# A scan-and-feed-forward layer on eight cores: time-step sums one projection earlier, waits by bank, splits moved to VectorE's tail, a later token load

## The chip, the cores and the metric

One Trainium2 chip, all 8 of its cores. Every core runs the same program on its own 256 tokens (and the tokens before them). The metric is the device time in microseconds of the slowest core; lower is better. Two dies hold four cores each.

## The reference

```
x = u                                    # (1, 2048, 512), float32
# Mamba-2-like mixer
zxbcdt = layernorm(x) @ in_proj_w.T      # z 1024, xBC 1280, dt 64
xBC = silu(causal_conv4(xBC) + conv_b);  xs, B, C = split(xBC)
dt  = softplus(dt_raw + dt_bias);        A = -exp(A_log)
y   = chunked_scan(xs, dt, A, B, C) + xs * D        # 64 heads, state 128
y   = y * silu(z)
y   = y * rsqrt(mean(y*y) + eps) * norm_weight
x   = x + y @ out_proj_w.T
# feed-forward between Walsh-Hadamard transforms
h   = fwht(layernorm(x) * SU_ug)
h   = silu(h @ W_gate.T * s_gate) * (h @ W_up.T * s_up)
x   = x + fwht(h * SU_dp) @ W_down.T * s_down
```

All inputs and outputs are float32. Products that need full precision are made of split parts: a value is written as a rounded high part and a low part (value minus high part), and each product is three matmuls (high by high, low by high, high by low).

## The kernel before, in words

Each core needs the scan's state at the start of its own 256 tokens, so it also computes over the 1792 tokens before them. The first half of the program (`scan_phase`) runs in this order:

1. **Opening.** Layernorm statistics of the own tokens (group 0), their transposes, and 11 projections (`project_own`, one weight tile of 128 columns each: the time step, C, B and eight tiles of x), then eight tiles of z (`project_z`).
2. **Four blocks of earlier tokens** (512, 512, 512, 256), b = 0 to 3. In each, TensorE runs ten projections (`project(b, i)`, i = 0 to 9: time step, B, eight tiles of x) of 12 matmuls each, L1303 to L1305. Between them lie other pieces of work at places that are written out by hand: in block 0 the scan over the own tokens; in every block the transposes and state products of the block before (`rows`, `add_rows`, at the places `ROWS_AT`), the transposes of the normalised tokens of the block two ahead (`transpose_norm`, at `NORM_AT`), the first eight tiles of the rotated down-weights (`rotate`, at `ROT_AT`), and `decay_sums`, the suffix sums of the time steps, after the projection `AFTER_SUM[b]`.
3. **Tail.** Rows and state products of the last block, the product of the state with C, the gate.

Then all engines meet at a barrier, and the second half (`out_phase`) does the output projection and the feed-forward. The change doesn't touch it.

Each engine has its own program, in a fixed order, and engines meet only at semaphores. What matters around the change:

- **PSUM banks.** Projections alternate between the two halves of `pj`. A projection waits (`free_bank`) until the user two turns before has been evacuated. `decay_sums` and `dt_rows` each take one turn, so `AFTER_SUM` also says which bank each later projection gets. `t_ps` is shared by the rotations and by some of the transposes; `s_ps` and `x_ps` serve the other transposes and `rows`.
- **ScalarE (ACT)** rounds weights to their high part (`high_weights`), evacuates each projection in two copies (`evacuate_own` L694/L695, `evacuate` L716/L717), rounds the transposed tokens (`high_part` L686), and applies silu and exp, each of which may need a table load.
- **VectorE (DVE)** makes low parts of tokens (`low_part` L974), runs three convolution steps per tile (`taps` L989, in pairs of tiles), the softplus of the time step (`start_dt`, then `finish_dt`, L1006 to L1044), weighs rows (`weigh` L1064), sums the state (`add_state` L1071), and takes layernorm statistics (`norm`, L959 and L964).
- **GpSimd (POOL)** makes low parts of the weights in the opening (`low_weights` L497), reciprocal roots (`root`), copies of the three halo columns, and low parts of the output weights during block 3 (`low_out` L612).
- **SyncE (SP)** issues nearly all loads, in one queue: `load_u(1)`, a token load of 1 MB for block 0, stands after the fourth of 11 weight loads of 256 KB.

In the opening GpSimd's program reads: root(0), low_weights(1), (2), (3), root(1), low_weights(4) to (10). A root(g) waits for the statistics norm(g) of VectorE. In VectorE's program norm(1) stands before the own softplus and before all own convolutions.

## Time and profile before

| | |
|---|---|
| time of the kernel, median of 3 runs | 396.81 us (395.58 to 396.90) |
| the profiled execution's own time | 398.6 us |
| span of its slowest core (core 6) | 396.8 us |
| spans of the other cores | 390.4 to 396.6 us |
| TensorE busy | 338.6 us (85% of the span) |
| VectorE busy | 262.5 us (66%) |
| ScalarE busy | 210.9 us (53%) |
| GpSimd busy | 144.7 us (36%) |
| DMA | 36.38 MB, mean 92 GB/s |

The span is the time from the first to the last instruction of a core; the execution's own time lies 1.8 us above it. Busy shares are averages over stages with different limits, so what a stage is worth is read from where TensorE stands still in it and what ends each wait. Times in the rows are microseconds from the span's start; core 6 is shown.

### The profile page before, as it was taken

How to read it: one execution, taken by the hardware profiler on the slowest of the kernel's cores; microseconds unless marked ns; L12 is line 12 of the kernel's file. 1: busy time of each engine (PE TensorE's matmuls, PEld its weight loads, DVE VectorE, ACT ScalarE, POOL GpSimd, SP SyncE). 2: the span in 40 equal slices, each digit the busy share in tenths (PEclk: the TensorE clock that was granted, in tenths of full speed). 3: DMA queues.
4: the chain of work that ended last, by engine and by line, in shares of the span. 5: the costliest groups of instructions: out<-in, count | busy, mean ns of one | idle time of the engine just before them, and what ended most of it. 6: DMA issues, size and time to landing. Idle time of an engine off the chain costs nothing. (4 is left out here: it accounts for less than half of the span.)

```text
span 396.8 us, 5838 instructions; the slowest of 8 cores (390.4 to 396.8 us)
## 1 busy us (share of the span) xinstructions
PE 338.6 (85%) x2044; PEld 272.3 (69%) x2044; DVE 262.5 (66%) x451; ACT 210.9 (53%) x388; POOL 144.7 (36%) x180
## 2 busy tenths in 40 slices
PE   0668988998999895989999789955779999999994
PEld 0557876686867673756777567645456599999993
DVE  2489993597979675685689946695566455444424
ACT  1356657972727562368634675364054665566531
POOL 3558231355542311102253206233202257555640
PEclk9979998999999897899999899977989998999999
DMA  7995212000015100001110331070056557454201
GB/s 159 310 312 126 68 24 58 6 7 2 7 32 181 29 0 15 12 2 53 53 55 1 136 144 40 28 212 0 0 171 228 188 212 236 161 161 124 63 0 53
DMA packets 22788, 36.38 MB, mean 92 GB/s; under 512 B 4840, under 2 KB 6120, under 8 KB 22760
## 3 DMA queue, kind: packets, MB, share of 16 engines
q1 hardware_dynamic: 20888, 34.68, 27.2%
q0 software_dynamic: 1872, 1.34, 2.1%
q8 instruction: 16, 0.26, 0.3%
q14 instruction: 12, 0.10, 0.1%
HBM read 31.89 MB, written 4.92 MB: 93 GB/s over the span
## 5 line engine op out<-in xcount | busy, mean ns | idle before, releaser
L1303 PE MATMUL pj<-xt_hi,w_hi 128*128 128x512 f32 (+4 forms) x204 | 83.0, 407 | 9.9 <-ACT even_blocks L695 4.5
L1305 PE MATMUL pj<-xt_hi,w_lo 128*128 128x512 f32 (+4 forms) x204 | 74.4, 365 | 0.0
L1304 PE MATMUL pj<-xt_lo,w_hi 128*128 128x512 f32 (+4 forms) x204 | 74.3, 364 | 0.0
L1303 PEld LDWEIGHTS pj<-xt_hi,w_hi 128*128 128x128 f32 (+1 forms) x204 | 40.6, 199 | 21.4 <-issue 11.8
L989 DVE SCALAR_TENSOR_TENSOR even_blocks<-raw,scan_vectors,even_blocks 128x256 f32<-128x256 f32 (+1 forms) x84 | 51.9, 682 | 2.6 <-ACT even_blocks L717 2.4
L1304 PEld LDWEIGHTS pj<-xt_lo,w_hi 128*128 128x128 f32 (+1 forms) x204 | 40.7, 200 | 8.1 <-issue 3.5
L1305 PEld LDWEIGHTS pj<-xt_hi,w_lo 128*128 128x128 f32 (+1 forms) x204 | 40.4, 198 | 6.2 <-issue 0.4
L716 ACT ACTIVATE raw<-pj 128x512 f32<-128x512 f32 (+1 forms) x36 | 19.6, 544 | 45.1 <-PE pj L1305 45.0
L989 DVE SCALAR_TENSOR_TENSOR odd_blocks<-raw,scan_vectors,odd_blocks 128x512 f32<-128x512 f32 x54 | 41.1, 820 | 0.9 <-ACT odd_blocks L717 0.7
L1996 PE MATMUL gu_ps<-xt_hi,gu_w_hi 128*128 128x256 f32 x128 | 36.6, 286 | 0.9 <-DVE xt_lo L1899 0.9
L512 POOL COPY halo<-raw 128x3 f32<-128x3 f32 x27 | 8.3, 308 | 78.0 <-ACT even_blocks L717 40.4
L1998 PE MATMUL gu_ps<-xt_hi,gu_w_lo 128*128 128x256 f32 x128 | 36.6, 286 | 0.0
L1997 PE MATMUL gu_ps<-xt_lo,gu_w_hi 128*128 128x256 f32 x128 | 36.5, 285 | 0.0
L1727 POOL TENSOR_TENSOR gu_w_lo<-gu_w_raw,gu_w_hi 128x512 fp32r<-128x512 f32 x16 | 21.4, 1342 | 31.4 <-ACT gu_w_hi L1762 30.8
L1064 DVE TENSOR_TENSOR x_weighted<-x_ps,decay_to_end 128x1024 f32<-128x1024 f32 x13 | 15.9, 1222 | 20.0 <-PE x_ps L1401 19.9
L1908 DVE SCALAR_TENSOR_TENSOR z<-gu_ps,ffn_vectors,z 128x256 f32<-128x256 f32 x16 | 7.7, 484 | 31.4 <-ACT z L1817 31.4
L1415 PE MATMUL st_ps<-x_weighted,b_rows 128*128 128x512 f32 x56 | 26.5, 598 | 1.2 <-DVE x_weighted L1064 1.0
L1996 PEld LDWEIGHTS gu_ps<-xt_hi,gu_w_hi 128*128 128x128 f32 x128 | 25.0, 195 | 1.7 <-DVE xt_lo L1899 1.1
L1997 PEld LDWEIGHTS gu_ps<-xt_lo,gu_w_hi 128*128 128x128 f32 x128 | 25.0, 195 | 0.5
L1998 PEld LDWEIGHTS gu_ps<-xt_hi,gu_w_lo 128*128 128x128 f32 x128 | 25.0, 195 | 0.0
L506 POOL COPY raw<-halo 128x3 f32<-128x3 f32 x36 | 15.7, 439 | 21.7 <-DVE odd_blocks L989 15.6
L1733 POOL TENSOR_TENSOR w_lo<-dn_w_raw,w_hi 128x512 fp32r<-128x512 f32 x16 | 21.2, 1324 | 5.0 <-ACT w_hi L1771 5.0
(257 smaller groups left out, 774.3 us busy)
## 6 DMA issues: line engine op xcount, KB each, us to landing
gu_w_raw<-in_w_gate SPq DMA_DIRECT2D x16, 256.0 KB, 3.4
gu_w_raw<-in_w_up SPq DMA_DIRECT2D x16, 256.0 KB, 3.9
dn_w_raw<-rotated_dram SPq DMA_DIRECT2D x16, 256.0 KB, 2.7
u_tiles<-in_u SPq DMA_DIRECT2D x3, 1024.0 KB, 13.9
odd_blocks<-in_w_in SPq DMA_DIRECT2D x10, 256.0 KB, 12.5
rotated<-in_w_down SPq DMA_DIRECT2D x8, 256.0 KB, 2.8
rotated_dram<-rotated SPq DMA_DIRECT2D x8, 256.0 KB, 2.0
u_tiles<-in_w_out SPq DMA_DIRECT2D x2, 1024.0 KB, 7.6
```

The costliest lines, as they stand in the source:

```text
L716: nc.scalar.activation(raw[:, ci % NSL, HALO:HALO + size], src[:, 0:size], ACT.Copy)
L989: ins = nc.vector.scalar_tensor_tensor(acc, raw[:, ci % NSL, k:k + size], cw[:, t, k:k + 1], acc, ALU.mult, ALU.add)
L1064: nc.vector.tensor_tensor(heads(xw[n % 2]), heads(src[:]), ew[b % 2][:, 1 + s, :].unsqueeze(2).broadcast_to([P, NH, HD]), ALU.mult).then_i ...
L1303: nc.tensor.matmul(dst, hi_w[:, k, 0:m], hi[:, k], start=(k == 0), stop=False)
L1304: nc.tensor.matmul(dst, hi_w[:, k, 0:m], lo[:, k], start=False, stop=False)
L1305: ins = nc.tensor.matmul(dst, lo_w[:, k, 0:m], hi[:, k], start=False, stop=(k == KD - 1))
L1415: ins = nc.tensor.matmul(st_mem[:, h * 512:(h + 1) * 512], b_rows[n % 2][:], xw[n % 2][:, h * 512:(h + 1) * 512], start=(s == 0), stop=(s ...
L1727: nc.gpsimd.tensor_tensor(wgu_lo[:, r, 1], gu_raw[:, e % GU_RAW, 1], r32(wgu_hi[:, r, 1]), ALU.subtract).then_inc(u_lo, 1)
L1733: nc.gpsimd.tensor_tensor(wd_lo[:, n % DRING], dn_raw[:, n % DN_RAW], r32(wd_hi[:, n % DRING]), ALU.subtract)\
L1996: nc.tensor.matmul(dst, wgu_hi[:, r, half, k, :], xh_hi[:, k, :], start=(k == 0), stop=False)
L1997: nc.tensor.matmul(dst, wgu_hi[:, r, half, k, :], xh_lo[:, k, :], start=False, stop=False)
L1998: ins = nc.tensor.matmul(dst, wgu_lo[:, r, half, k, :], xh_hi[:, k, :], start=False, stop=(k == KD - 1))
```

## The change

- `AFTER_SUM` goes from (9, 9, 9, 8) to (9, 8, 8, 8): in blocks 1 and 2 the sums of the time steps are made after projection 8, not after projection 9. ScalarE's exp of them then stands before its evacuation of tile 8.
- To have its input ready, `finish_dt` on VectorE moves up: in blocks 1 and 2 from the start of step 7 into step 6, behind weigh and low_part and ahead of the convolution of tiles 4 and 5; in block 3 from the start of step 7 to the start of step 6.
- Waits by bank: `rotate`, which writes `t_ps`, waits only for the low parts of those transposes that used `t_ps`, no longer for those of (1, 5) and (1, 7), which used `s_ps`. The last transposes of block 3's tokens (g = 3, k = 3) wait only for the first of them. `copy_z(q)` waits for its own two tiles of z instead of all eight.
- The low parts of the output weights (`low_out`, eight subtractions of 128x512) leave GpSimd, where they stood in block 3, and go to VectorE: two after `add_state(2)`, three after the last weigh, one after `add_state(3)`, and two among the last gate products.
- The token load `load_u(1)` is issued after the seventh weight load, not after the fourth. `root(1)` moves behind low_weights(7) on GpSimd, and `norm(1)` behind conv_own(1) on VectorE.

```diff
-AFTER_DT, AFTER_SUM = 2, (9, 9, 9, 8)
+AFTER_DT, AFTER_SUM = 2, (9, 8, 8, 8)
@@ sync
-                if p == 3:
+                if p == 6:
                     load_u(1)
@@ gpsimd
                 low_weights(p)
-                if p == 3:
+                if p == 7:
                     root(1)
...
-                    if b == NBK - 1 and i:
-                        low_out(i - 1)
@@ scalar
             def copy_z(q):
-                act.wait_ge(z_done, TI)
+                act.wait_ge(z_done, 2 * q + 2)
@@ vector
-            norm(1)
             dve.wait_ge(o_u, 1)
             start_softplus(w2, w3, w4)
             conv_own(0)
             conv_own(1)
+            norm(1)
             conv_own(2)
...
                 for i in range(2, NB + 1):
-                    if i == 7:
+                    if b == NBK - 1 and i == 6:
                         finish_dt(b)
                     if (b, i) in ROWS_AT:
                         weigh(b - 1, ROWS_AT[b, i])
                     if (b, i) in NORM_AT:
                         low_part(b + 2, NORM_AT[b, i])
+                    if (b, i) in ((1, 6), (2, 6)):
+                        finish_dt(b)
...
             add_state(b - 1)
+            low_out(0)
+            low_out(1)
             weigh(b, 0)
             weigh(b, 1)
+            low_out(2)
+            low_out(3)
+            low_out(4)
             add_state(b)
+            low_out(5)
             for q in range(TI // 2):
+                if q >= 2:
+                    low_out(4 + q)
@@ tensor
+                elif g == 3 and k == 3:
+                    pe.wait_ge(xt_lo_done, g * KD + 1)
                 elif g:
                     pe.wait_ge(xt_lo_done, g * KD + k)
...
-                pe.wait_ge(xt_lo_done, KD * 3 + sum(slot <= (b, i) for slot in NORM_AT))
+                drained = [(slot[0] - 1) * KD + k + 1 for slot, k in NORM_AT.items() if slot <= (b, i) and slot not in ((1, 5), (1, 7))]
+                pe.wait_ge(xt_lo_done, KD * 3 + max(drained))
```

## Rows read from the trace of the kernel before

**Rows 1.** TensorE's waits: releaser, total us, times, longest us.
```profile
PE pj L1370 <- DVE d_a L1044: 4.8, 2, 4.2
PE pj L1303 <- ACT even_blocks L695: 4.5, 4, 2.3
PE t_ps L1297 <- DVE xt_lo L974: 4.3, 1, 4.3
PE s_ps L1399 <- ACT even_blocks L734: 4.1, 1, 4.1
...
PE pj L1303 <- ACT z L747: 2.3, 1, 2.3
```

**Rows 2.** Timeline of the opening, TensorE and ScalarE: start, duration, line, count, idle before.
```profile
42.34 0.60 PE L1281 MATMUL t_ps<-ident,u_tiles 128*128 128x128 f32 x4
...
22.07 0.63 ACT L667 ACTIVATE w_hi<-odd_blocks 128x512 fp32r<-128x512 f32 x1 [3.32 <-DMA odd_blocks<-in_w_in]
...
57.42 2.52 ACT L729 ACTIVATE even_blocks<-even_blocks 128x256 f32<-128x256 f32 x3
```

**Rows 3.** Timeline of the opening, VectorE and GpSimd.
```profile
21.43 2.47 DVE L959 BATCH_NORM_STATS2 stats<-u_tiles 128x6 f32<-128x512 f32 x4 [1.00 <-DMA u_tiles<-in_u]
...
24.27 0.23 POOL L486 TENSOR_SCALAR var_eps<-mean_var 128x4 f32<-128x4 f32 x1 [4.13 <-DVE mean_var L964]
...
26.21 5.78 POOL L497 TENSOR_TENSOR w_lo<-odd_blocks,w_hi 128x512 fp32r<-128x512 f32 x4
```

**Rows 4.** One line's instructions, L989 from 28 to 44 us: durations ns min/median/max.
```profile
L989 DVE SCALAR_TENSOR_TENSOR even_blocks<-raw,scan_vectors,even_blocks x24: 471/475/1596, 28.0 to 43.3; 128x256 f32<-128x256 f32 x24
```

**Rows 5.** Timeline of block 1, TensorE.
```profile
154.81 2.04 PE L1297 MATMUL t_ps<-rotated,tile_hadamard 128*128 128x512 f32 x2 [4.26 <-DVE xt_lo L974]
...
161.40 0.27 PE L1399 MATMUL s_ps<-ident,odd_blocks 128*128 128x128 f32 x1
...
172.18 0.33 PE L1399 MATMUL s_ps<-ident,odd_blocks 128*128 128x128 f32 x1 [1.96 <-DVE xt_lo L974]
```

**Rows 6.** Stretches of TensorE: from:to, us, busy (count), granted clock, DMA share, GB/s.
```profile
154.80:161.20 6.40, 6.39 (x14) 0.52 0.11 41
```

**Rows 7.** Timeline of block 1, VectorE.
```profile
153.97 0.69 DVE L974 TENSOR_TENSOR xt_lo<-s_ps,xt_hi 128x512 fp32r<-128x512 f32 x1
...
162.58 1.23 DVE L1064 TENSOR_TENSOR x_weighted<-x_ps,decay_to_end 128x1024 f32<-128x1024 f32 x1 [7.92 <-PE x_ps L1401]
...
167.70 0.28 DVE L1006 TENSOR_SCALAR dt_work<-dt_work 128x256 f32<-128x256 f32 x1
...
171.10 0.42 DVE L1044 TENSOR_TENSOR d_a<-dt_work,scan_vectors 128x256 f32<-128x256 f32 x1
```

**Rows 8.** Timeline at the border of blocks 2 and 3, TensorE.
```profile
232.65 0.39 PE L1303 MATMUL pj<-xt_hi,w_hi 128*128 128x256 f32 x1 [1.06 <-ACT decay_to_end L819]
```

**Rows 9.** Timeline of block 3's end, TensorE.
```profile
265.57 1.01 PE L1370 MATMUL pj<-d_a,later 128*128 128x192 f32 x2 [4.19 <-DVE d_a L1044]
...
274.12 0.48 PE L1399 MATMUL s_ps<-ident,even_blocks 128*128 128x128 f32 x1 [4.12 <-ACT even_blocks L734]
```

**Rows 10.** Timeline of block 3's end, ScalarE.
```profile
263.03 1.28 ACT L819 ACT_TABLE_LOAD   x1
...
267.37 0.33 ACT L819 ACTIVATE decay_to_end<-pj 128x192 f32<-128x192 f32 x1 [3.05 <-PE pj L1372]
...
270.03 0.39 ACT L716 ACTIVATE raw<-pj 128x256 f32<-128x256 f32 x1 [2.33 <-PE pj L1305]
```

**Rows 11.** Timeline of block 3's end and the tail, VectorE and GpSimd.
```profile
256.38 1.23 DVE L1064 TENSOR_TENSOR x_weighted<-x_ps,decay_to_end 128x1024 f32<-128x1024 f32 x1 [3.12 <-PE x_ps L1401]
...
274.95 1.93 POOL L598 TENSOR_TENSOR state<-state,decay_to_end 128x1024 f32<-128x1024 f32 x1 [2.22 <-DVE state L1071]
...
281.38 1.22 DVE L1071 TENSOR_TENSOR state<-st_ps,state 128x1024 f32<-128x1024 f32 x1 [2.43 <-PE st_ps L1415]
...
286.28 1.35 DVE L1255 TENSOR_TENSOR y<-y,z 128x512 f32<-128x512 f32 x1
```

More of the change, by code:

```diff
@@ L607, in gate @@
                 nc.gpsimd.tensor_tensor(v, v, g, ALU.mult).then_inc(y_gated, 1)
-            def low_out(t):
-                pool.wait_ge(o_hi, t + 1)
-                n = out_slot(t)
-                nc.gpsimd.tensor_tensor(w_lo[:, n].rearrange("p k m -> p (k m)"), o_raw[:, t, :],
-                                        r32(w_hi[:, n]).rearrange("p k m -> p (k m)"), ALU.subtract).then_inc(o_lo, 1)
             head(0, 0)
@@ L1124, in own_state, with low_out @@
                     nc.vector.tensor_tensor(state[:], x_ps[:], state[:], ALU.add).then_inc(state_done, 1)
+            def low_out(t):
+                dve.wait_ge(o_hi, t + 1)
+                n = out_slot(t)
+                nc.vector.tensor_tensor(w_lo[:, n].rearrange("p k m -> p (k m)"), o_raw[:, t, :],
+                                        r32(w_hi[:, n]).rearrange("p k m -> p (k m)"), ALU.subtract).then_inc(o_lo, 1)
             norm(0)
```

## The prediction, made before the changed kernel ran

> **What bounds the kernel now.** I read TensorE's waits first, because it is busy for most of the span, and then the timelines around the long ones. The first half of the program is a line of projections on TensorE that stops at a few places, and the waits name them [rows 1]: 4.3 us before a rotation for VectorE's low part, 4.2 before the time-step sums of block 3 for VectorE's `d_a`, 4.1 before the last rows for ScalarE's silu, 4.5 in four pieces in the opening for evacuations, and 2.3 behind z. Where TensorE stands still, the releasing engine is on the path, and where it doesn't, the others are covered. So each edit is priced by when TensorE may go on. Two more things are to be seen. After a stop of four microseconds TensorE runs on at half of its full clock for a while: from 154.8 to 161.2 us the granted clock is 0.52 [rows 6], the lower of its two levels, 1.2 GHz. And VectorE and GpSimd disturb each other: the same convolution step takes 0.47 us, and up to 1.60 us while GpSimd is subtracting weights [rows 4].
>
> **The opening (later token load, norm and root moved).** ScalarE waits 3.32 us for the fifth weight tile, until 22.07 [rows 2], and VectorE has the 1 MB of tokens at 21.43 [rows 3]. With the tokens behind three more weight loads, that tile should come when the token load's 3.3 us (1 MB at the roughly 310 GB/s of that stretch, an estimate from when VectorE and ScalarE were released) is taken out: about 18.8. The evacuations then wait no more for a DMA. VectorE has been free since 20.43 (21.43 less its 1.00 idle), so the own softplus starts near 20.9. It took 3.9 us (from the end of the norm, 24.1, to the first convolution step, 28.0 [rows 3, 4]), so it ends at 24.8. The first pair of convolutions, against GpSimd's subtractions, takes 4.5 us (six steps of 0.47, of which one or two meet a subtraction at 1.1 more each; the bounds are 2.8 with none and 9.6 with all [rows 4]): 29.3. The second pair, with GpSimd idle, takes 2.4 to 2.8: 31.8. The moved norm takes 2.7 (21.43 to 24.1): 34.5.
>
> GpSimd is a queue too. Behind low_weights(7) it now stands at root(1) until that norm is done, and low_weights(8), (9), (10) stand behind it. The root takes 1.94 (24.27 to 26.21 [rows 3]), some 0.5 more beside the convolutions, and a low part 1.45 (5.78 for four): projection 8 can start at 34.5 + 2.4 + 1.4 = 38.3. TensorE will have come there by about 31.3, since projections 3 to 7 no longer wait long, so this is a new stop of 7 us, after which I expect the half clock. A projection of 12 matmuls of 512 columns took 5.5 us at half clock (about 155.9 to 161.4 [rows 5, 6]); of 260 columns that makes 2.8, and 1.4 at full. Two nearly at half and one at full: 2.8 + 2.2 + 1.4 = 6.4, and the transposes behind the last own projection start at 44.7 instead of 42.34 [rows 2]. I take **+2.3 us**; bounds -0.5 (the convolutions meet no subtraction, which brings projection 8 forward by 1.7 to 36.6, the clock stays, and GpSimd's two further low parts pace the rest) and +4 (all three at half, and one more pair of steps blocked).
>
> Of z: `copy_z` by bank is priced at nothing. TensorE's 2.3 us wait there [rows 1] ends with ScalarE's copy, but ScalarE is in three silus from 57.42 to 59.9 [rows 2], which lie ahead of the copy in its program, and the last z product is done before that. The cover is ScalarE's own queue; were it gone, up to 2.3 could be gained.
>
> **Block 1 (waits by bank).** The rotation at (1, 5) waits 4.26 us, until VectorE's low part of transposes in `s_ps` is done (153.97 + 0.69) [rows 5, 7]. It writes `t_ps`, whose low part is long done. So it goes at 150.5, and the projection behind it starts at 151.0 and takes 2.8 at full clock instead of 5.5: it ends at 153.9. The rows of step 6 come next, and they do need that low part, at 154.7. They started at 161.40, so **-6.7 us**, and a stop of 0.8 stays. From there VectorE sets the pace: after weigh (which sat idle 7.92 us for these rows [rows 7]) it has the convolution and finish_dt, in the old or the new order, 163.7 to 171.5, and then the low part for which the rows of step 8 wait (172.18, idle 1.96 [rows 5]). The swap of finish_dt (3.8 us, 167.70 to 171.52 [rows 7]) and the convolution leaves their sum as it is, so this stop stays and the gain is carried whole. Bound: -4.3 if the half clock comes anyway. What the swap makes late is the convolution of tiles 4 and 5, by 3.8; the evacuation of tile 8, which needs the raw slot of tile 4, comes some 9 us after it, so nothing waits. The changed wait of the last transposes is free: the rows just ahead of them wait for the same low part.
>
> In block 1 the sums and projection 9 only swap places. ScalarE's exp now comes ahead of tile 8's evacuation and keeps its one table load, so 0. In **block 2** the same stop at step 8 stays (VectorE's order swaps there too). At the border to block 3, projection 1 waits 1.06 for that exp [rows 8]; with the exp done before the last evacuation it doesn't, and ScalarE's following table load and silu start earlier by about as much: **-1.0 us** (0 to -1.1).
>
> **Block 3 (finish_dt at the start of step 6, no low_out on GpSimd).** VectorE idles 3.12 us ahead of weigh at 256.38 [rows 11], so from 253.26. finish_dt took 3.8 us on operands twice as wide [rows 7] and so at most that here: it fits, or delays weigh by 0.7. `d_a` is ready by 257.1, and TensorE, which came to the sums at 261.38 (265.57 less 4.19 [rows 9]), goes on. ScalarE has its exp table loaded at 264.31 [rows 10]; the sums and projection 9 took 4.4 us at half clock (265.57 to 270.0) and take about 3 at full: done at 264.5. The rest of the chain is ScalarE's: from the evacuation at 270.03 [rows 10] to the rows at 274.12 [rows 9] it is 4.1 us, of evacuation, rounding, table load and two silus. 264.5 + 4.1 = 268.6, against 274.12: -5.5. VectorE's convolutions lose GpSimd's eight subtractions as neighbours, which should give 0.2 more at two small stops: **-5.7 us** (-4.2, the bare stop, to -6.5).
>
> **Tail (low_out on VectorE).** Each costs some 0.69, as the low part of the same shape [rows 7]. Two fall between add_state(2) and the weigh, where TensorE still transposes; three before add_state(3), which waits 2.43 [rows 11], so 2.1 fit; one after it while TensorE multiplies the state. The first two run beside GpSimd's state decay (1.93 [rows 11]), which may push the weigh by 0.3. The last two stand among the gate products, with nothing beside them: 1.4. **+1.7 us** (+0.7 to +5). The Trainium skill, "SBUF — State Buffer", section "SBUF: two separate sides", has it that VectorE instructions with two SBUF inputs and GpSimd ones exclude each other for a whole instruction. The trace agrees, where a gate sum takes 1.35 us [rows 11] against the 0.69 of its shape; by the rule's worst case the tail would cost 1.9 for the decay in place of 0.3, some 1.6 more than my sum.
>
> **Sum:** +2.3 - 6.7 - 1.0 - 5.7 + 1.7 = **-9.4 us**, on a profiled execution of 398.6 us (span 396.8). That execution is 1.8 above the median of the runs, 396.81, so I forecast 396.8 - 9.4 = **387.4 us**. The feed-forward half isn't touched and moves as a whole.
>
> **Rivals.**
> - *The opening costs nothing* (0.13). If the norm is done before TensorE arrives, projection 8 isn't late, and the DMA wait is gained as well. For it: four waits of 4.5 us there go [rows 1]. Against it: GpSimd's order. 387.4 - 2.3 - 0.6 = 384.5.
> - *The half clock comes anyway* (0.10). Block 1 keeps stops of 0.8 and 2 us, and if the clock still falls the gain there is the bare 4.3, and in block 3 the bare 4.2: 387.4 + 2.4 + 1.5 = 391.3. The Trainium skill, "TensorE: Matmul & The Clock Gate", section "Part 1: The HAM clock gate (the "warmup" mystery)", calls the ramp under 1% of a typical span and not worth modelling; leaving it out gives about this number. The trace has the clock fall behind each of the stops of 4 us, and 2.7 us lost in one projection.
> - *z by bank releases TensorE* (0.05): -2.3, 385.1.
> - *The rotation's stop only moves* to the rows behind it (0.04): the projection between them fills it, but if VectorE's low part came later by as much, block 1 would give nothing: 394.1.
> - *The tail is VectorE's* (0.05): all eight low parts on the path, 5.5, with the decay and two gate sums in their way, 1.9 + 2 x 0.7, is 8.8 in place of 1.7: 394.5. It decides once add_state(3) starts late.
> - *Slower: the moved time-step sums hold the raw slots* (0.03). In blocks 1, 2 and 3 the convolution of tiles 4 and 5 comes 3.8 later; if evacuations, and with them TensorE's banks, waited for it each time, it would cost 3 x 3.8 = 11.4: 398.8. It decides only when tile 8's evacuation comes within 3.8 us of that convolution, against 9 now.
>
> **How the numbers follow.** The forecast has 0.60, with its own range 385 to 390.5. The range of 8 in 10 takes in the opening, z and clock cases: 384.0 to 391.6. A change under 0.5% (2 us) can't be told from none by this measurement. Faster than 394.8: all but the slower case and about half of the tail and stop-moves cases, with something for what I overlooked: 0.93; within: 0.04; slower: 0.03.
>
> **What would show it.** The rotation at (1, 5) without idle before it, and the rows of step 6 released by L974 after less than 1 us; no `d_a` wait at L1370; L1303 not waiting for L819; GpSimd's low parts with a gap of about 7 us behind the seventh, and TensorE stopped before projection 8; TensorE's wait behind z still near 2.3; ScalarE's silu still ending a wait of about 4 us before the last rows; L1255 of the last product 1.4 later after the first yff product. The prediction fails if GpSimd's stop at root(1) is much longer or absent, or if the clock follows another pattern than the stops.

## The result, and the profile after

The changed kernel takes **386.82 us** (median of 4 runs, 386.61 to 388.0) against 396.86 us (4 runs, 395.58 to 398.11): ratio 0.975, 95% interval 0.972 to 0.979. The forecast was 387.4 with a range of 384.0 to 391.6. The profiled execution took 386.9 us. On the chip of the second and third group of experiments below, cores 0 to 3 had a lower granted clock than cores 4 to 7 in nearly all runs of every kernel, so there whole times carry no ratio, and I compare stages, and the span of the slowest of cores 4 to 7 ("cores 4-7", the median over the runs in which their mean clock was above 0.9). The page of the changed kernel begins:

```profile
span 385.1 us, 5838 instructions; the slowest of 8 cores (380.5 to 385.1 us)
...
PE 333.8 (87%) x2044; PEld 270.0 (70%) x2044; DVE 258.5 (67%) x459; ACT 211.2 (55%) x388; POOL 133.6 (35%) x172
```

Of the four largest entries of TensorE's waits in [rows 1], three are changed: those of `d_a`, of the rotation, and of the opening's evacuations, which were 4.5 in four pieces and are 1.2. The waits after, on core 0 (releaser, total us, times, longest us):

```profile
PE pj L1314 <- POOL w_lo L497: 6.4, 1, 6.4
...
PE s_ps L1410 <- ACT even_blocks L726: 4.4, 1, 4.4
PE s_ps L1410 <- DVE xt_lo L966: 2.5, 2, 1.9
...
PE pj L1314 <- ACT z L739: 2.3, 1, 2.3
...
PE pj L1314 <- ACT even_blocks L687: 1.2, 1, 1.2
...
PE pj L1381 <- DVE d_a L1036: 0.5, 1, 0.5
```

The rotation (now L1308) isn't among them. `d_a` holds TensorE for 0.5 in place of 4.8, and the 0.5 is block 0's. The silu's wait before the last rows stays (4.4), and so does the 2.3 behind z. A new wait of 6.4 is GpSimd's low part of a weight tile, in the opening.

A busy TensorE stands in a fixed order, so its line can be cut at instructions that both kernels have, and each stage has its own duration. This table is worked out from the start times in the traces (median of the eight cores, and in brackets the shortest and longest where they differ by over 0.3):

| stage of TensorE's line, us | before | after |
|---|---|---|
| first matmul to the z products | 29.3 (28.9-31.0) | 31.5 (30.0-33.2) |
| z products to block 0's first projection | 17.7 | 17.6 |
| block 0 | 70.3 (68.7-70.4) | 70.3 |
| block 1: dt rows to the rows of step 6 | 29.0 (27.4-30.5) | 23.8 (22.2-23.8) |
| to block 2's rows of step 8 | 56.4 (55.6-57.2) | 55.7 |
| over the stop behind those rows and the border, to block 3's dt rows | 19.6 (18.0-19.6) | 16.2 |
| block 3, dt rows to the last sums | 29.0 | 24.0 |
| last sums to the last rows | 8.5 (7.7-8.5) | 7.4 |
| last rows to the first yff product | 8.5 (8.5-9.6) | 9.5 (9.3-9.8) |
| yff to the feed-forward half | 7.9 | 9.0 |
| feed-forward half | 106.6 (105.8-106.8) | 106.5 (106.0-106.9) |

From the first matmul to the feed-forward half that is 276.3 before and 264.9 after. On core 6, which the rows ahead of the prediction show, the parts are: opening +2.1 (z products at 42.88 and 44.93), block 1 -6.6, block 2 with its border -3.4, block 3 -6.1 (37.55 to 31.44 from its dt rows to the last rows), tail +2.0.

**The opening.** VectorE, then GpSimd, then TensorE, core 0 (start, duration, line, count, idle before and its releaser):

```profile
25.01 5.84 DVE L981 SCALAR_TENSOR_TENSOR even_blocks<-raw,scan_vectors,even_blocks 128x256 f32<-128x256 f32 x12
30.78 2.47 DVE L951 BATCH_NORM_STATS2 stats<-u_tiles 128x6 f32<-128x512 f32 x4
```
```profile
33.61 0.38 POOL L486 TENSOR_SCALAR var_eps<-mean_var 128x4 f32<-128x4 f32 x1 [7.39 <-DVE mean_var L956]
...
35.94 1.46 POOL L497 TENSOR_TENSOR w_lo<-odd_blocks,w_hi 128x512 fp32r<-128x512 f32 x1
```
```profile
37.45 0.58 PE L1314 MATMUL pj<-xt_hi,w_hi 128*128 128x260 f32 x1 [6.42 <-POOL w_lo L497]
...
44.31 0.60 PE L1291 MATMUL t_ps<-ident,u_tiles 128*128 128x128 f32 x4
```

One engine waits behind the other: the norm begins at 30.8 (forecast 31.8), GpSimd stands 7.4 us at the root, and projection 8 starts at 37.45 (forecast 38.3), after a stop of 6.4. Then the half clock, longer than forecast (stretches: us, busy, granted clock, DMA share, GB/s):

```profile
36.00:42.80 6.80, 5.35 (x24) 0.51 0.61 87
42.80:47.00 4.20, 4.20 (x28) 0.98 0.33 109
```

**Block 1.** TensorE on core 0, in place of [rows 5]:

```profile
152.11 1.02 PE L1308 MATMUL t_ps<-rotated,tile_hadamard 128*128 128x512 f32 x2
...
156.44 0.33 PE L1410 MATMUL s_ps<-ident,odd_blocks 128*128 128x128 f32 x1 [0.57 <-DVE xt_lo L966]
```

The stage takes 23.8 on six cores and 22.2 on cores 4 and 5, and the start of the block decides which. TensorE stands still for 1.8 us on every core ahead of the last products of the own scan (L1511), as it did before the change. Behind that stop the clock fell on the six cores and not on the two. The stretches behind it, on core 0 and on core 4:

```profile
134.90:139.00 4.10, 4.10 (x75) 0.58 0.22 66
```
```profile
132.20:136.30 4.10, 4.06 (x82) 1.00 0.22 68
```

**Block 2.** Here the forecast saw no gain in the stop at step 8, which lies behind the rows of that step. TensorE before (core 6), and VectorE and GpSimd beside it:

```profile
221.12 0.44 PE L1281 MATMUL t_ps<-ident,u_tiles 128*128 128x128 f32 x2 [2.97 <-DVE xt_lo L974]
```
```profile
219.36 1.37 DVE L1044 TENSOR_TENSOR d_a<-dt_work,scan_vectors 128x256 f32<-128x256 f32 x1
```
```profile
218.99 1.46 POOL L607 TENSOR_TENSOR y<-y,z 128x512 f32<-128x512 f32 x1
```

and TensorE and VectorE after (core 0):

```profile
215.31 0.44 PE L1291 MATMUL t_ps<-ident,u_tiles 128*128 128x128 f32 x2 [2.04 <-DVE xt_lo L966]
```
```profile
210.52 0.42 DVE L1036 TENSOR_TENSOR d_a<-dt_work,scan_vectors 128x256 f32<-128x256 f32 x1
```

The same `d_a` product takes 1.37 us before and 0.42 after. Before, it started at 219.36 while GpSimd's gate product ran from 218.99 to 220.45, and it stood directly ahead of the low part for which TensorE waited; 1.37 less 0.42 is 0.95, and the stop shrank by 0.93. Behind the stop the granted clock was 0.66 before (221 to 226) and 1.00 after (215.3 to 220.3):

```profile
221.00:226.00 5.00, 4.88 (x15) 0.66 0.31 103
```
```profile
215.30:220.30 5.00, 4.99 (x25) 1.00 0.32 100
```

The 1.06 at the border [rows 8] is gone; the first projection there waits no more for `exp_sums`.

**Block 3.** finish_dt of block 3 on VectorE, before (core 6) and after (core 0):

```profile
260.97 2.04 DVE L1008 SCALAR_TENSOR_TENSOR dt_work<-dt_work 128x128 f32<-128x128 f32 x3
...
263.37 1.17 DVE L1010 TENSOR_SCALAR dt_work<-dt_work 128x128 f32<-128x128 f32 x1
```
```profile
244.52 0.95 DVE L1000 SCALAR_TENSOR_TENSOR dt_work<-dt_work 128x128 f32<-128x128 f32 x3
...
245.83 0.23 DVE L1002 TENSOR_SCALAR dt_work<-dt_work 128x128 f32<-128x128 f32 x1
```

Beside GpSimd's low_out (before, it ran from 260.94 to 262.21 and from 263.09 to 264.46) the same eight operations took 4.7 us, 260.72 to 265.44; alone they take 2.7.

**The tail.** VectorE on core 0:

```profile
259.31 3.02 DVE L1121 TENSOR_TENSOR w_lo<-u_tiles,w_hi 128x512 fp32r<-128x512 f32 x2
262.25 1.21 DVE L1056 TENSOR_TENSOR x_weighted<-pj,decay_to_end 128x1024 f32<-128x1024 f32 x1
...
267.89 1.22 DVE L1063 TENSOR_TENSOR state<-st_ps,state 128x1024 f32<-128x1024 f32 x1 [0.98 <-PE st_ps L1426]
```

The first two low parts stand beside GpSimd's state decay and take 3.02 in place of 2 x 0.69; the decay takes 2.31 in place of 1.93 [rows 11]. `add_state(3)` still waits, 0.98 in place of 2.43, so VectorE doesn't set that stretch. The weigh (L1056) starts 2.51 us behind the last rows, against 2.21 in undo_low_out below, but TensorE's state products start 3.89 us behind them in both.

### The profile page after: what moved, and what is told of

The parts are those of the page before. It is cut to its first block and busy times, and to the rows that moved or that the text cites. A ratio compares the mean times of both kernels' runs of the same rounds, so it can differ in the third digit from the quotient of the medians.

```text
span 385.1 us, 5838 instructions; the slowest of 8 cores (380.5 to 385.1 us)
## 1 busy us (share of the span) xinstructions
PE 333.8 (87%) x2044; PEld 270.0 (70%) x2044; DVE 258.5 (67%) x459; ACT 211.2 (55%) x388; POOL 133.6 (35%) x172
## 5 line engine op out<-in xcount | busy, mean ns | idle before, releaser
L1314 PE MATMUL pj<-xt_hi,w_hi 128*128 128x512 f32 (+4 forms) x204 | 81.0, 397 | 10.6 <-POOL w_lo L497 6.4
L1316 PE MATMUL pj<-xt_hi,w_lo 128*128 128x512 f32 (+4 forms) x204 | 73.3, 360 | 0.0
L1315 PE MATMUL pj<-xt_lo,w_hi 128*128 128x512 f32 (+4 forms) x204 | 73.1, 359 | 0.0
L981 DVE SCALAR_TENSOR_TENSOR even_blocks<-raw,scan_vectors,even_blocks 128x256 f32<-128x256 f32 (+1 forms) x84 | 44.4, 591 | 6.9 <-ACT even_blocks L687 5.1
L708 ACT ACTIVATE raw<-pj 128x512 f32<-128x512 f32 (+1 forms) x36 | 19.6, 544 | 40.8 <-PE pj L1316 40.7
L506 POOL COPY raw<-halo 128x3 f32<-128x3 f32 x36 | 15.7, 442 | 46.8 <-DVE even_blocks L981 27.4
L512 POOL COPY halo<-raw 128x3 f32<-128x3 f32 x27 | 7.4, 274 | 65.5 <-ACT odd_blocks L709 33.6
L1919 DVE SCALAR_TENSOR_TENSOR z<-gu_ps,ffn_vectors,z 128x256 f32<-128x256 f32 x16 | 7.7, 484 | 31.8 <-ACT z L1828 31.8
L1056 DVE TENSOR_TENSOR x_weighted<-x_ps,decay_to_end 128x1024 f32<-128x1024 f32 x13 | 15.9, 1222 | 11.3 <-PE x_ps L1412 11.3
```

The source lines that it names most:

```text
L708: nc.scalar.activation(raw[:, ci % NSL, HALO:HALO + size], src[:, 0:size], ACT.Copy)
L981: ins = nc.vector.scalar_tensor_tensor(acc, raw[:, ci % NSL, k:k + size], cw[:, t, k:k + 1], acc, ALU.mult, ALU.add)
L1056: nc.vector.tensor_tensor(heads(xw[n % 2]), heads(src[:]), ew[b % 2][:, 1 + s, :].unsqueeze(2).broadcast_to([P, NH, HD]), ALU.mult).then_i ...
L1314: nc.tensor.matmul(dst, hi_w[:, k, 0:m], hi[:, k], start=(k == 0), stop=False)
L1315: nc.tensor.matmul(dst, hi_w[:, k, 0:m], lo[:, k], start=False, stop=False)
L1316: ins = nc.tensor.matmul(dst, lo_w[:, k, 0:m], hi[:, k], start=False, stop=(k == KD - 1))
```

## The experiments

Twelve kernels, in three groups of four, each group on one chip. In the second and third group cores 4-7 took 393.55 and 393.65 us in the kernel before, and 383.0 and 382.2 in the changed kernel.

Some stages take one of two times, 1.6 us apart, in one and the same kernel: block 0 68.7 or 70.3, block 1 22.2 or 23.8. Where I call a stage "as after", I mean one of the two.

### First group: one part undone at a time

The kernel before took 398.08 us in this group. The changed kernel wasn't run in it, so the stages are compared with those of its first profile.

**undo_opening**: token load, root(1) and norm(1) where they were.

```diff
-                if p == 6:
+                if p == 3:
                     load_u(1)
...
-                if p == 7:
+                if p == 3:
                     root(1)
...
+            norm(1)
             dve.wait_ge(o_u, 1)
             start_softplus(w2, w3, w4)
             conv_own(0)
             conv_own(1)
-            norm(1)
```

> The changed kernel with the opening as before (token load after the fourth weight, root(1) behind low_weights(3), norm(1) ahead of the own softplus). Theory: in the changed kernel GpSimd's low_weights(8) stands behind root(1), and TensorE stops 6.5 us before projection 8 and then runs at half clock; undone, the z products start 2.0 us earlier against a core with the same first matmul, and the rest moves with them: 386.8 - 2.0 = 384.8. Rival 1, the later load pays elsewhere in the opening (ScalarE no longer waits 3.3 us for a weight): undoing it costs, 387.5 to 388.5. Rival 2, the wait behind z takes it all: 386.8.

384.15 us (three runs; a fourth took 392.39), ratio 0.964 (0.961 to 0.968). The stage up to the z products takes 29.5 (28.7-30.7) in place of 31.5, as in the kernel before. So the moved opening costs 2.0 us, and every one of the other parts does without it. The later stages are as after, but block 0 took 68.7 on five of the eight cores, where the first profile of the changed kernel has 70.3 on all. Later profiles of the changed kernel have 68.7 on some cores too, so I don't put that down to the edit.

**undo_rotate_wait**: the rotation waits for all low parts again.

```diff
-                drained = [(slot[0] - 1) * KD + k + 1 for slot, k in NORM_AT.items() if slot <= (b, i) and slot not in ((1, 5), (1, 7))]
-                pe.wait_ge(xt_lo_done, KD * 3 + max(drained))
+                pe.wait_ge(xt_lo_done, KD * 3 + sum(slot <= (b, i) for slot in NORM_AT))
```

> The changed kernel with rotate waiting for the low parts of all transposes so far, as before. Theory: the stop of 4.3 us at (1, 5) returns and with it the half clock over the next projection: +6.6, 393.4, with the granted clock at 0.5 for the projection behind the rotation. Rival 1, the clock has nothing to do with this stop: +4.3, 391.1. Rival 2, the rows behind the rotation would have waited anyway: +0 to +1, 387.

393.4 us, ratio 0.987 (0.981 to 0.992). TensorE on core 0, and its stretch behind the stop:

```profile
155.77 2.04 PE L1307 MATMUL t_ps<-rotated,tile_hadamard 128*128 128x512 f32 x2 [4.25 <-DVE xt_lo L966]
```
```profile
155.80:162.10 6.30, 6.30 (x14) 0.56 0.11 42
```

Stop and half clock are back as in [rows 5, 6], and the stage takes 28.9 (27.4-30.4). This one wait is the whole of block 1's gain.

**undo_sums_early**: in blocks 1 and 2 sums after projection 9 and finish_dt at step 7.

```diff
-AFTER_DT, AFTER_SUM = 2, (9, 8, 8, 8)
+AFTER_DT, AFTER_SUM = 2, (9, 9, 9, 8)
...
-                    if b == NBK - 1 and i == 6:
+                    if i == (6 if b == NBK - 1 else 7):
                         finish_dt(b)
...
-                    if (b, i) in ((1, 6), (2, 6)):
-                        finish_dt(b)
```

> The changed kernel with AFTER_SUM (9, 9, 9, 8) and finish_dt of blocks 1 and 2 at the start of step 7. Theory of the prediction: only TensorE's 1.06 us wait for the exp at the border of blocks 2 and 3 returns, 387.8. Rival, from the trace after the change: the order of finish_dt and the convolution sets when VectorE is done with the low part before step 8 of block 2, since its last sums met GpSimd's gate product there (1.37 us for 0.42): the stop grows from 2.1 to 3.0, the clock falls behind it, and with the border it is +3.4, 390.2.

389.6 us, ratio 0.979 (0.975 to 0.983). Block 2's step 8 and border take 19.6 (18.0-19.6) again, and all other stages are as after. TensorE on core 0:

```profile
212.38 0.44 PE L1289 MATMUL t_ps<-ident,u_tiles 128*128 128x128 f32 x2 [2.97 <-DVE xt_lo L966]
223.93 0.39 PE L1312 MATMUL pj<-xt_hi,w_hi 128*128 128x256 f32 x1 [1.04 <-ACT decay_to_end L811]
```

Both waits are back, the border's 1.04 and the step's 2.97. The prediction had only the first. The pair is worth 3.4 us with the half clock and 1.8 without, which left open whether the sums or finish_dt had shortened the step's stop; undo_finish12 below tells them apart.

**undo_low_out**: all eight low parts of the output weights on GpSimd in block 3 again, finish_dt as changed.

```diff
@@ gpsimd
+                    if b == NBK - 1 and i:
+                        low_out(i - 1)
@@ vector
-            low_out(0)
-            low_out(1)
             weigh(b, 0)
             weigh(b, 1)
-            low_out(2)
-            low_out(3)
-            low_out(4)
             add_state(b)
-            low_out(5)
...
-                if q >= 2:
-                    low_out(4 + q)
```

> The changed kernel with the eight low parts of the output weights back on GpSimd in block 3. Theory: from the last rows to the output projection it takes 2.0 us less, and block 3 takes 0.4 to 0.8 more (steps of VectorE that meet GpSimd's subtractions): 385.2 to 385.6. Rival: with finish_dt in step 6 the subtractions now meet it and the weigh behind it, which TensorE waits for, and block 3 loses more than the tail gains: 387.5 or above.

385.49 us, ratio 0.967 (0.964 to 0.970). Block 3 up to its last sums grows from 24.0 to 24.7, and yff to the feed-forward half shrinks from 9.0 to 7.9. TensorE on core 0, here and after:

```profile
273.75 0.80 PE L1936 MATMUL dn_ps<-w_hi,gated_hi 128*128 128x512 f32 x1 [4.18 <-DVE gated_lo L1849]
```
```profile
278.13 0.79 PE L1942 MATMUL dn_ps<-w_hi,gated_hi 128*128 128x512 f32 x1 [5.25 <-DVE gated_lo L1855]
```

So with finish_dt early, moving low_out to VectorE costs 1.1 and brings 0.7: 0.4 too much. The theory had 2.0 less in the tail; the rest of the tail's cost isn't low_out's.

### Second group

**changed_again**: the changed kernel itself.

> The changed kernel itself once more, beside the next ones on one chip, since the runs of the kernel before differ by 1.2 us between the two chips so far. Expected: 0.975 of the kernel before; from first matmul to z 31 to 32 us, rows of step 6 in block 1 23.8 or 22.2 us after the time-step rows, 16.2 us over step 8 and the border, 24.0 over block 3.

390.2 us (before 401.71); cores 4-7: 383.0.

**undo_finish3**: finish_dt of block 3 at step 7.

```diff
-                    if b == NBK - 1 and i == 6:
+                    if b == NBK - 1 and i == 7:
                         finish_dt(b)
```

> The changed kernel with finish_dt of block 3 back at the start of step 7. Theory: TensorE waits again for d_a before the sums of block 3; without GpSimd's subtractions beside it finish_dt takes 2.8 in place of 4.8 us and the stop is 2 to 3 us instead of 4.2, and about half of it is given back where ScalarE has its exp table ready: +2.5 to +4.3 against the changed kernel, seen between the time-step rows and the sums of block 3. Rival: the stop of 4.2 was GpSimd's doing, and with low_out gone it is below 1 us: +0 to +1.

392.86 us; cores 4-7: 386.55. The stage to the last sums takes 26.1 in place of 24.0, with this stop on core 5:

```profile
252.06 0.59 PE L1381 MATMUL pj<-d_a,later 128*128 128x192 f32 x2 [1.92 <-DVE d_a L1036]
```

Not 4.19 as in [rows 9]. With the low parts off GpSimd, a late finish_dt costs 2.1; with an early finish_dt, low parts on GpSimd cost 0.7; both together, as before, cost 5.0 in this stage. So the two costs don't add up: each makes the other larger. The half clock isn't what divides the cases, since it came behind this shorter stop too, on six of the eight cores. The stretch behind the stop, core 5:

```profile
252.60:256.60 4.00, 2.86 (x17) 0.58 0.25 96
```

Cores 4-7 took 3.6 more than the changed kernel, and the stage explains 2.1 of it. No other stage of the profile is longer by more than the 1.6 between its two times, so the rest stays open.

**root_last_only**: root(1) behind all of GpSimd's low parts, nothing else.

```diff
                 low_weights(p)
-                if p == 7:
-                    root(1)
                 if p == 8:
...
+            root(1)
             pool.dma_start(expand[:], a["c_expand"]).then_inc(setup, 16)
```

> The changed kernel with root(1) behind all low_weights and nothing else. Theory: projection 8 no longer stops, but ScalarE stands at its scalings behind evacuation 6 until the root is there, so the stop moves to projection 10: from the first matmul to z 29 to 30 us in place of 31.5. Rival, the root was the only cause of the stop: 24 to 26 us.

388.81 us; cores 4-7: 382.5, against 383.0. The stage up to z is 28.8 (28.3-31.8) in place of 31.2, the next one 18.1 in place of 17.6. The stop has moved to ScalarE, which stands at the scalings of the tokens with the evacuations behind them:

```profile
34.77 1.52 ACT L669 ACTIVATE u_tiles<-u_tiles,minus_mean_rstd,rstd 128x512 f32<-128x512 f32 x2 [3.81 <-POOL minus_mean_rstd L492]
```
```profile
37.16 0.36 PE L1313 MATMUL pj<-xt_hi,w_hi 128*128 128x260 f32 x1 [3.17 <-ACT even_blocks L686]
```

**opening_rebuilt**: root(1) behind the low parts, the scalings `apply(1, i)` behind ScalarE's own evacuations, and the transposes of these tokens two z products later. VectorE's order and the token load are those of the changed kernel.

```diff
+            root(1)      (behind the last low_weights, as above)
@@ scalar
-                if i in (6, 7):
-                    apply(1, 2 * i - 12)
-                    apply(1, 2 * i - 11)
+            for i in range(NORM[1]):
+                apply(1, i)
@@ tensor
-                if i == NM - 1:
-                    transpose_norm(1, 0)
             for t in range(TI):
                 project_z(t)
+                if t == 1:
+                    transpose_norm(1, 0)
```

> The changed kernel with root(1) behind all low_weights on GpSimd, ScalarE's four scalings of the block 0 tokens behind its last evacuation of the opening, and the first of their transposes behind the second z tile. Theory: projections 8 to 10 wait for neither the root nor the scalings; from the first matmul to the z products it takes 24 to 26 us instead of 31.5, ScalarE's silus move with it, and the whole is 6 to 8 us faster: 379 to 381 where the changed kernel gives 386.8. Rival: what was waited for is made up at the start of block 0, where the own decays, their round trip through DRAM and VectorE's convolutions set the time: 384.5 or above.

384.38 us; cores 4-7: 377.8, 5.2 less than the changed kernel on the same chip. The stage up to z takes 24.4 (24.0-26.5) in place of 31.2, and the next one 18.4 in place of 17.6. TensorE and GpSimd on core 5:

```profile
28.96 0.36 PE L1312 MATMUL pj<-xt_hi,w_hi 128*128 128x260 f32 x1 [2.64 <-ACT even_blocks L686]
...
40.19 0.66 PE L1289 MATMUL t_ps<-ident,u_tiles 128*128 128x128 f32 x4 [0.22 <-ACT u_tiles L669]
```
```profile
33.40 0.37 POOL L486 TENSOR_SCALAR var_eps<-mean_var 128x4 f32<-128x4 f32 x1 [0.38 <-DVE mean_var L954]
```

The norm is no earlier than in the changed kernel (30.6 against 30.8), but nothing that TensorE needs soon is queued behind what waits for it. The theory had 6 to 8 us; 5.2 came. The scalings and the transposes moved together, so what each is worth isn't shown.

### Third group

**changed_third**: the changed kernel itself.

> The changed kernel itself, as the measure for the three beside it. Every theory: 386.8 us and a ratio of 0.975 to the kernel before, as in its first runs.

391.14 us (before 401.02); cores 4-7: 382.2.

**rebuilt_both**: opening_rebuilt, and on GpSimd six of the low parts behind the last state decay, with the high part of the last tile behind the last silus. (The opening is that of opening_rebuilt; the words "ahead of the own convolutions" in the expectation are a slip.)

```diff
@@ gpsimd
             decay_state(NBK - 1)
+            for t in range(2, TI):
+                low_out(t)
@@ scalar
-                    if b == NBK - 1 and i >= 2:
+                    if b == NBK - 1 and 2 <= i < NB:
...
+            high_out(TI - 1)
@@ vector: only low_out(0) and low_out(1) stay, ahead of the weigh
```

> The changed kernel with the opening rebuilt (norm and root in one piece ahead of the own convolutions, as in opening_rebuilt) and the tail split otherwise: low_out 0 and 1 stay on VectorE ahead of the last weigh, 2 to 7 go back to GpSimd, but behind the last state decay, and the high part of the last weight tile goes behind the last silus. Theory (the two gains lie in different stages of TensorE's line and so add up): from the first matmul to z 24.4 us in place of 31.5 and at most 1 back in the stage behind it; from yff to the feed-forward half 7.9 in place of 8.96; from the last sums to the last rows up to 0.5 less; 378.5 us in all. Rival A (the feed-forward half takes the gain back, since its weights then come late): the stage up to z is shorter by 7 and the half from its first matmul longer by more than 2, 381 us or more. Rival B (GpSimd's subtractions in the tail block VectorE's as much as the moved work saved): yff to the feed-forward half stays at 8.96 and the stage before it grows by 0.5 to 1: 380.5.

384.18 us; cores 4-7: 376.0, 6.2 less than the changed kernel (the theory had 8.3), 17.65 less than the kernel before. Up to z 24.4 (24.0-26.7), the next stage 18.5, last sums to last rows 6.9 in place of 7.4, yff to the feed-forward half 7.9 in place of 9.0; only from the last rows to yff is it 9.9 (9.3-10.1) in place of 9.4. So rival B fails in its main step, yff to the feed-forward half, while the stage before it did grow by the 0.5 that it named. The feed-forward half takes 105.6 on cores 4 to 7, against 105.3 for the changed kernel, so rival A falls. Block 0 took 68.7 on six of the eight cores, against three in the changed kernel's profile of this group, and how much of the 6.2 that is the runs don't show. TensorE on core 5:

```profile
265.12 0.79 PE L1943 MATMUL dn_ps<-w_hi,gated_hi 128*128 128x512 f32 x1 [4.17 <-DVE gated_lo L1856]
```

It is the fastest of the kernels here, on stages and on cores 4-7; the total of 378.5 in the expectation wasn't reached.

**undo_finish12**: finish_dt of blocks 1 and 2 at the start of step 7, the sums still early.

```diff
-                    if b == NBK - 1 and i == 6:
+                    if i == (6 if b == NBK - 1 else 7):
                         finish_dt(b)
...
-                    if (b, i) in ((1, 6), (2, 6)):
-                        finish_dt(b)
```

> The changed kernel with finish_dt of blocks 1 and 2 back behind the convolution at the start of step 7; block 3 keeps it at step 6, and the sums stay one projection ahead. Theory (the gain of the border came from the stop at step 8 of block 2, which shrank because finish_dt's last operation no longer stood beside GpSimd's gate): the stage from the rows of step 7 to the dt rows of block 3 goes back from 16.16 to 17.0, and to 19.6 when TensorE's clock falls behind the stop; the stop before the rows of step 8 is near 3 us again; 387.6 to 390.2 us in all. Rival (it was the earlier sums alone): that stage stays at 16.16 and the time at 386.8.

393.51 us; cores 4-7: 383.9, 1.7 more than the changed kernel. The stage takes 17.1 on two cores and 18.7 on six. Core 5 and core 4, TensorE at the stop and the stretch behind it; the last fence is VectorE on core 5:

```profile
213.88 0.44 PE L1289 MATMUL t_ps<-ident,u_tiles 128*128 128x128 f32 x2 [2.99 <-DVE xt_lo L966]
```
```profile
210.99 0.44 PE L1289 MATMUL t_ps<-ident,u_tiles 128*128 128x128 f32 x2 [2.98 <-DVE xt_lo L966]
```
```profile
213.80:218.00 4.20, 4.12 (x22) 1.00 0.33 63
```
```profile
211.00:216.00 5.00, 5.00 (x18) 0.66 0.64 198
```
```profile
212.12 1.37 DVE L1036 TENSOR_TENSOR d_a<-dt_work,scan_vectors 128x256 f32<-128x256 f32 x1
```

The `d_a` product is back at 1.37 and the stop at 2.99. finish_dt's place, and by it the meeting with GpSimd's gate, makes this stop; the early sums make the border's 0.9 (18.0 less 17.1).

**undo_z_and_transposes**: two waits as before.

```diff
-                act.wait_ge(z_done, 2 * q + 2)
+                act.wait_ge(z_done, TI)
...
-                elif g == 3 and k == 3:
-                    pe.wait_ge(xt_lo_done, g * KD + 1)
```

> The changed kernel with two of its waits as before: the copies of z wait for all z products again, and the last transposes of each block wait for VectorE's low part of their own step. Theory (both are covered, as the prediction priced them): the stage behind z stays at 17.6 us, block 1 at 23.8 or 22.2, and the time within 0.3 of the changed kernel. Rival (z by bank was worth the wait of TensorE behind z): the stage behind z grows by up to 2.3, to 19.9, and the time to 389.1.

390.39 us; cores 4-7: 383.0, against 382.2. The stages are those of the changed kernel: 17.6 behind z, 22.2 or 23.8 in block 1. TensorE on core 5 waits behind z as ever:

```profile
59.06 0.65 PE L1312 MATMUL pj<-xt_hi,w_hi 128*64 128x512 f32 x1 [2.29 <-ACT z L739]
```

No stage shows a worth of either edit. Cores 4-7 took 0.8 more, within the 380.8 to 383.6 of the changed kernel's own runs.

## Why the prediction was right, and where it was not

- **The opening, +2.3: measured +2.1** (core 6), 2.0 by undo_opening. The chain norm, root, low part, projection 8 ran as worked out, within a microsecond at each step. The norm was 1.0 early, and that was a reading of mine: one step of the first pair did meet a subtraction (1.49 us, beside GpSimd's low part from 24.93 to 26.22), as I had it, but the others start 0.40 us apart, where I added up their durations of 0.47. So twelve steps took 5.8 us in place of 7, and projection 8 restarted at 37.45. The three projections behind the stop then took 6.9, forecast 6.4. My lower bound tied an early restart to a clock that stays, and that didn't happen.
- **Block 1, -6.7: measured -6.6** on core 6, all of it by the rotation's wait (undo_rotate_wait). The stop that stays before the rows of step 6 is 0.57, forecast 0.8. Between the medians the stage gains 5.2, and from core to core it varies with where the clock fell. The cores that took only 27.4 before took 57.2 in the next stage, in place of 55.6; core by core the gain over both stages is 5.2 to 8.1.
- **Block 2 and the border, -1.0: measured -3.4. This is the step that failed**: "in block 2 the same stop at step 8 stays". I took VectorE's swap of finish_dt and convolution as neutral, since their sum stays the same. It isn't: in the old order the last product of finish_dt met GpSimd's gate and took 1.37 in place of 0.42 (undo_finish12). That 0.95 was on the path, and at this place the clock fell behind a stop of 3 us (on seven of eight cores before) and behind the stop of 2 us on none, which gave another 1.6. Elsewhere it fell behind shorter stops, so this is what the runs show here and no rule. The border's own part was sized right: 1.0 forecast, 0.9 measured.
- **Block 3, -5.7: measured -6.1.** Right in its main step: the sums no longer wait, and the silu's stop stays (4.40). The block (dt rows to last rows) takes 37.55 before and 31.44 after. With finish_dt early and the low parts still on GpSimd (undo_low_out) it takes 32.10, so the early finish_dt is worth 5.45, forecast 5.5, and GpSimd's absence another 0.7, forecast 0.2. That second term is mis-sized and isn't a separate one: with finish_dt late (undo_finish3) the block takes 33.6, so taking the low parts away first would have brought 3.9, because finish_dt took 4.7 us beside them and takes 2.7 alone.
- **The tail, +1.7: measured +2.0, by other terms.** The last two low parts cost 1.05 (7.9 to 9.0, and back in undo_low_out) and not 1.4, since one took the place of a gate sum's blocked time: that sum takes 1.04 now, 1.35 before [rows 11]. The 0.3 for the weigh was forecast as TensorE's, and TensorE didn't wait for it. The other 0.9 is the clock, which my sum had at nothing here, so that the two come close is luck. The stretches behind the last rows, after (core 0) and before (core 6), with the granted clock in the fourth place:

```profile
259.70:264.00 4.30, 4.26 (x19) 0.50 0.00 0
264.00:267.00 3.00, 3.00 (x7) 0.86 0.00 0
```
```profile
274.10:277.50 3.40, 3.38 (x18) 0.58 0.00 0
277.50:282.60 5.10, 3.84 (x10) 1.00 0.00 0
```

  In undo_low_out this stage is 9.4 too (8.6-9.6), so it isn't low_out's. Why the clock stayed low for longer isn't shown; in the later profiles of the changed kernel the stage takes 8.8 to 9.9. The Trainium skill ("SBUF — State Buffer", section "SBUF: two separate sides") has such a pair of instructions exclude each other for a whole instruction. The trace agrees: beside the state decay the two low parts lost 1.6 of the 1.9 that I had as the worst case. None of it reached TensorE.
- **The total.** The terms sum to -9.4, the stages of core 6 to -12.0, the profiled executions differ by 11.7 and the medians by 10.0. The 2.4 that block 2 gained beyond the forecast is nearly hidden in the total, because the profiled execution of before was 1.8 above its median and that of after was not. That 387.4 came within 0.6 of 386.8 is in part this luck.
- **The rivals.** "The rotation's stop only moves" and "the tail is VectorE's" are excluded by rows. "z by bank" is excluded by undo_z_and_transposes. "The half clock comes anyway" fails at the places that it priced: the rows of step 6 in block 1 (0.57 us of stop) and the sums of block 3 (none). It isn't a matter of long stops alone, though. On core 0 the clock fell before the second half behind stops of 6.42, 2.29, 1.78 and 4.40 us: in the opening, behind z, at the start of block 1 and before the last rows. Behind the second and third it also fell before the change, on seven and on four of the cores, and the sum had no term for either. The Trainium skill's page "TensorE: Matmul & The Clock Gate", section "Part 1: The HAM clock gate (the "warmup" mystery)", puts the ramp under 1% of a typical span. Here one fall of the clock at step 8 of block 2 cost 1.6 us, 0.4% of the span, and core 0 has four such falls before the second half, so the measurement decides. "Moved sums hold the raw slots": no evacuation waited for a convolution there.

## What to carry to other kernels

Before calling a swap of two pieces on one engine neutral, look at what the other engine of a contending pair does at each place: 0.95 us of contention ahead of the last waiter was worth 2.5 with the clock behind it. Where two edits both relieve the same stop, price them together: with the other in place they looked worth 2.1 and 0.7, and together they were worth 5.0. And a wait is moved well only if what stands behind it in that engine's queue isn't needed soon: the moved token norm cost 2 us with the root ahead of three low parts in GpSimd's queue, and with the root, the scalings and the transposes moved too the kernel was 5 us faster than with the root there.

## What the runs showed of the hardware

The granted clock after a stop of about 3 us isn't determined by its length: in one execution of undo_finish12 it fell behind a stop of 2.98 on core 4 (0.66) and not behind one of 2.99 on core 5 (1.00), and the stage took 18.7 and 17.1. In opening_rebuilt it fell behind one of 2.64 (the stretch behind it, core 5):

```profile
28.90:33.00 4.10, 4.04 (x21) 0.58 1.06 230
```

Shorter stops show the same. Behind the 1.8 us at the start of block 1 the clock fell on six of eight cores of the changed kernel (0.58 on core 0, 1.00 on core 4). Behind the 2.29 at z it fell on all eight, and on core 4 of the kernel before it didn't: there block 0 took 68.7 in place of 70.3. Behind the 1.92 of undo_finish3 it fell on six of eight. Yet with the stop of 2.04 in block 2 the stage took 16.1 to 16.2 on every core of every kernel that has it. Behind every stop of 4.2 us or more that I read the clock fell. So stage times come in steps of some 1.6 us, and an edit's worth differs from core to core; what decides a single case the runs don't show. Also new to me was that a VectorE instruction with one input, the 128x128 scale of finish_dt, was held as well beside a GpSimd subtraction: 1.17 us against 0.23.
